# Routing logits with the small matrix held still, tables fetched a stage ahead, five shared batches first

## The diff under test

The routing matrix, padded from 8 to 32 columns, becomes the stationary operand; four batches go into the four column groups of 32, so that 16 products of 512 columns make all logits, with experts on the partitions. They are copied to SBUF by DVE and ACT in turn and turned by 16 transposes, after which the row maximum and the subtraction run in four parts. The shared weights and the tables are fetched in the normalization stage before; the stage of layer 2 with its 128 experts gets the same treatment for its two tables. Five shared batches instead of seven run ahead of the experts, with seven naming products after a batch instead of five, and eleven batches run behind.

```diff
-    EARLY = 7
+    EARLY = 5
...
-            pe.wait_ge(tables, 32)
-            for n in range(TT):
-                mm = nc.tensor.matmul(PO[:, 0, n * E8:(n + 1) * E8], tile_of(n), wr[:], start=True, stop=True)
-            mm.then_inc(logit, 1)
+            for k in range(4):
+                for j in range(4):
+                    mm = nc.tensor.matmul(PH[32 * j:32 * j + 32, k], wr[:], H[:, 4 * k + j], start=True, stop=True, tile_position=(0, 32 * j))
+                mm.then_inc(lt_made, 1)
+
+            def turn_logits(k):
+                pe.wait_ge(lt_here[k % 2], k // 2 + 1)
+                for t in range(NT):
+                    out = PO[:, k, t * P:(t + 1) * P] if k < 2 else PH[:, k - 2, t * P:(t + 1) * P]
+                    tr = nc.tensor.transpose(out, lgT[:, k, t * P:(t + 1) * P], net.ident[:])
+                tr.then_inc(logit, 1)
+
+            for k in range(4):
+                turn_logits(k)
...
             def shared_up(b):
+                if b == 0:
+                    pe.wait_ge(less_max, 1)
...
-            pe.wait_ge(s_loaded, 48)
             shared_up(0)
             rank()
             for b in range(1, EARLY):
                 shared_up(b)
                 shared_down(b - 1)
                 if b >= 2:
-                    for q in range(5 * (b - 2), min(5 * (b - 1), MAPS0)):
+                    for q in range(7 * (b - 2), min(7 * (b - 1), MAPS0)):
                         name_rows(q)
...
         @block.scalar
         def _(act):
-            act.wait_ge(less_max, 1)
-            nc.scalar.activation(p[:], p[:], ACT.Exp).then_inc(exped, 1)
+            for k in (1, 3):
+                act.wait_ge(lt_made, k + 1)
+                nc.scalar.activation(lgT[:, k], PH[:, k], ACT.Copy).then_inc(lt_here[1], 1)
             for g in range(TT // 4):
+                if g == 2:
+                    act.wait_ge(less_max, 1)
+                    nc.scalar.activation(p[:], p[:], ACT.Exp).then_inc(exped, 1)
                 act.wait_ge(turned, g + 1)
...
-            dve.wait_ge(logit, 1)
-            lg = PO[:, 0].rearrange("p (n e) -> p n e", e=E8)
-            link(nc.vector.tensor_reduce(mx[:], lg, AX, ALU.max))
-            nc.vector.tensor_tensor(p[:], lg, over(mx[:]), ALU.subtract).then_inc(less_max, 1)
+            for quad in range(4):
+                of = slice(16 * quad, 16 * quad + 16)
+                dve.wait_ge(logit, quad + 1)
+                m = mx[:, of].rearrange("p (j t) -> p j t", j=4)
+                link(nc.vector.tensor_reduce(m, logits_of(quad), AX, ALU.max))
+                ins = nc.vector.tensor_tensor(p[:, of].rearrange("p (j t) e -> p j t e", j=4), logits_of(quad), m.unsqueeze(3).broadcast_to([P, 4, NT, E8]), ALU.subtract)
+            ins.then_inc(less_max, 1)
...
-        with nc.cleanup_on_exit():
-            norm_phase(net, "n3b_", 3, 1)
-        with nc.cleanup_on_exit():
-            token_experts_phase(net)
...
+            def fetch_shared(sp, fetched):
+                sp.dma_start(net.f3_wr[:], d["f3_wr"]).then_inc(fetched, 16)
+                sp.dma_start(net.f3_kf[:], d["k_route"].rearrange("a p n -> p a n")).then_inc(fetched, 16)
+                sp.dma_start(net.f3_w1s[:], d["f3_w1"][0]).then_inc(fetched, 16)
...
+            with nc.cleanup_on_exit():
+                norm_phase(net, "n3b_", 3, 1, fetch=fetch_shared)
+            with nc.cleanup_on_exit():
+                token_experts_phase(net)
```

More of the change, by code:

```diff
@@ L1398, in sem @@
             return nc.alloc_semaphore("f2_" + n)
-        wg = sb("wg", [P, E128])
-        kf = sb("kf", [P, 2, P])
+        wg, kf = net.f2_wg, net.f2_kf
         tri, ones = sb("tri", [P, P], BF16), sb("ones", [P, P], BF16)
@@ L1437, in slot_experts_phase @@
         choice_rows = net.ybuf.rearrange("(c p t) n -> p c t n", c=2, p=P)
-        tables, we_loaded, consts, ch = sem("tables"), sem("we_loaded"), sem("consts"), sem("chain")
+        we_loaded, consts, ch = sem("we_loaded"), sem("consts"), sem("chain")
         logits, lg_out, turned, rowed, kept = sem("logits"), sem("lg_out"), sem("turned"), sem("rowed"), sem("kept")
@@ L1456, in _ @@
         def _(sp):
-            sp.dma_start(wg[:], d["f2_wg"]).then_inc(tables, 16)
-            sp.dma_start(kf[:], d["k_route"].rearrange("a p n -> p a n")).then_inc(tables, 16)
             for k in range(8):
@@ L1653, in link @@
                 dve.wait_ge(ch, n_chain[0])
-            dve.wait_ge(tables, 32)
             nc.vector.memset(ones[:], 1.0)
@@ L1786, in sem @@
             return nc.alloc_semaphore("f3_" + n)
-        wr = sb("wr", [P, E8])
-        kf = sb("kf", [P, 2, P])
+        wr, kf, w1s, w2s, bs = net.f3_wr, net.f3_kf, net.f3_w1s, net.f3_w2s, net.f3_bs
         tri, ones = sb("tri", [P, P], BF16), sb("ones", [P, P], BF16)
@@ L1817, in token_experts_phase @@
         rows = sb("rows", [P, TT, P])
-        w1s = sb("w1s", [P, F4 * P])
-        w2s = sb("w2s", [P, F4, P])
-        bs = sb("bs", [P, F4 + 1])
         w1e = sb("w1e", [P, E8, F4 * P + F4])
@@ L1837, in token_experts_phase, with logits_of @@
         PI = PT[:, 1, P:P + NH]
-        tables, s_loaded, e_loaded = sem("tables"), sem("s_loaded"), sem("e_loaded")
+        lgT = hid[:, 1]
+        def logits_of(k):
+            bank = PO[:, k] if k < 2 else PH[:, k - 2]
+            return bank.rearrange("p (t j e) -> p j t e", j=4, e=32)[:, :, :, 0:E8]
+        e_loaded = sem("e_loaded")
         consts, ch = sem("consts"), sem("chain")
-        logit, less_max, exped = sem("logit"), sem("less_max"), sem("exped")
+        lt_here = [sem("lt_here_dve"), sem("lt_here_act")]
+        lt_made, logit, less_max, exped = sem("lt_made"), sem("logit"), sem("less_max"), sem("exped")
         turned, rowed = sem("turned"), sem("rowed")
@@ L1875, in _ @@
         def _(sp):
[L1876 to L1880, removed]
             for e in range(E8):
@@ L2042, in _ @@
         def _(act):
-            act.wait_ge(less_max, 1)
-            nc.scalar.activation(p[:], p[:], ACT.Exp).then_inc(exped, 1)
+            for k in (1, 3):
+                act.wait_ge(lt_made, k + 1)
+                nc.scalar.activation(lgT[:, k], PH[:, k], ACT.Copy).then_inc(lt_here[1], 1)
             for g in range(TT // 4):
+                if g == 2:
+                    act.wait_ge(less_max, 1)
+                    nc.scalar.activation(p[:], p[:], ACT.Exp).then_inc(exped, 1)
                 act.wait_ge(turned, g + 1)
                 nc.scalar.activation(rows[:, 4 * g:4 * g + 4].rearrange("p t n -> p (t n)"), PT[:, g % 2], ACT.Copy).then_inc(rowed, 1)
-            act.wait_ge(s_loaded, 48)
             def shared_gelu(b):
@@ L2148, in over @@
                 return ap.unsqueeze(2).broadcast_to([P, TT, n])
-            dve.wait_ge(tables, 32)
+            for quad in (0, 2):
+                dve.wait_ge(lt_made, quad + 1)
+                nc.vector.tensor_copy(lgT[:, quad], PH[:, quad]).then_inc(lt_here[0], 1)
             iota = kf[:, 1, 0:E8]
@@ L2250, in _ @@
             address(1)
-            dve.wait_ge(s_loaded, 48)
             adds, shares = [0], [0]
@@ L2898, in more_layouts @@
     out["f1_ln"] = np.stack([a["L1_ffn_ln_g"].T, a["L1_ffn_ln_b"].T], 1)
-    out["f3_wr"] = a["L3_ffn_Wr"]
+    out["f3_wr"] = np.concatenate([a["L3_ffn_Wr"], np.zeros([P, 32 - E8], a["L3_ffn_Wr"].dtype)], 1)
     out["f3_b2"] = a["L3_ffn_bproj"]
@@ L2952, in build, with fetch_route, sb @@
                 wide_head_phase(net, "a2_", 2)
-        with nc.cleanup_on_exit():
-            norm_phase(net, "n2b_", 2, 1)
-        with nc.cleanup_on_exit():
-            slot_experts_phase(net)
+        with ExitStack() as own:
+            net.f2_wg = own.enter_context(nc.sbuf_tensor("f2_wg", [P, E128], F32))
+            net.f2_kf = own.enter_context(nc.sbuf_tensor("f2_kf", [P, 2, P], F32))
+            def fetch_route(sp, fetched):
+                sp.dma_start(net.f2_wg[:], d["f2_wg"]).then_inc(fetched, 16)
+                sp.dma_start(net.f2_kf[:], d["k_route"].rearrange("a p n -> p a n")).then_inc(fetched, 16)
+                return 2
+            with nc.cleanup_on_exit():
+                norm_phase(net, "n2b_", 2, 1, fetch=fetch_route)
+            with nc.cleanup_on_exit():
+                slot_experts_phase(net)
         with nc.cleanup_on_exit():
             heads16_phase(net, "a3_", 3, causal=False, rope=True, w_sum=False)
-        with nc.cleanup_on_exit():
-            norm_phase(net, "n3b_", 3, 1)
-        with nc.cleanup_on_exit():
-            token_experts_phase(net)
+        with ExitStack() as own:
+            def sb(n, shape):
+                return own.enter_context(nc.sbuf_tensor("f3_" + n, shape, F32))
+            net.f3_wr, net.f3_kf, net.f3_bs = sb("wr", [P, 32]), sb("kf", [P, 2, P]), sb("bs", [P, F4 + 1])
+            net.f3_w1s, net.f3_w2s = sb("w1s", [P, F4 * P]), sb("w2s", [P, F4, P])
+            def fetch_shared(sp, fetched):
+                sp.dma_start(net.f3_wr[:], d["f3_wr"]).then_inc(fetched, 16)
```

(9 more changed lines are left out.)

## The program it belongs to

```python
xf = x.reshape(Bb * Tt, C)
shared = new_gelu(xf @ Wfc_s + bfc_s) @ Wproj_s + bproj_s
logits = xf @ Wr                                   # 128 -> 8
probs = jax.nn.softmax(logits, axis=-1)
topk_p, topk_i = jax.lax.top_k(probs, TOP_K)
topk_p = topk_p / jnp.sum(topk_p, axis=-1, keepdims=True)
gate = gate.at[jnp.arange(N)[:, None], topk_i].add(topk_p)
for e in range(N_EXPERTS):
    h = new_gelu(xf @ Wfc[e] + bfc[e]) @ Wproj[e] + bproj[e]
    routed = routed + h * gate[:, e:e + 1]
return (shared + routed).reshape(Bb, Tt, C)
```

## The kernel as it stood

| what | value |
|---|---|
| time, median of 3 runs | 5757.93 us (5757.81 to 5766.5) |
| the profiled execution | 5767.75 us, span 5765.9 us |
| TensorE (PE) busy | 5074.1 us, 88% of the span |
| last stage | 5233 to 5766 us of the span |
| PE busy, granted clock, 5233 to 5263 | 27.23 of 30 us, 0.50 |
| PE busy, granted clock, 5285 to 5310 | 25.00 of 25 us, 1.00 |
| PE busy, granted clock, 5310 to 5335 | 25.00 of 25 us, 1.00 |
| PE busy, granted clock, 5450 to 5700 | 246.68 of 250 us, 0.99 |
| PE busy, granted clock, 5700 to 5766 | 42.19 of 66 us, 0.85 |

### Its profile

One profiled execution on the slowest core, in us unless ns is written; L12 is line 12 of the kernel. 1 busy time (PEld: TensorE's weight loads), 2 busy tenths in 40 slices (PEclk: granted clock), 3 DMA queues, 4 the chain that ended last, 5 costly groups with the idle time before them and its releaser, 6 DMA issues. The chain is left out here.

```text
span 5765.9 us, 106274 instructions
## 1 busy us (share of the span) xinstructions
PE 5074.1 (88%) x38604; PEld 2637.6 (46%) x38604; DVE 3496.2 (61%) x5697; ACT 3201.5 (56%) x7249; POOL 2337.4 (41%) x1954
## 2 busy tenths in 40 slices
PE   6999879988885899998889999897746999978998
PEld 2444334334442566664356666544421222225895
DVE  5787532277773566664356666446747999945444
ACT  2666643446674566665256666533522888873463
POOL 3333100122211788884078888400153232200766
PEclk7999989979997899999989999999855999997999
DMA  3343211133331000000100000000222233312222
GB/s 106 109 115 112 64 38 51 39 100 108 110 96 30 7 7 7 7 5 23 56 6 7 7 7 5 5 2 1 90 76 71 82 93 100 90 40 67 65 73 81
DMA packets 302987, 311.30 MB, mean 54 GB/s; under 512 B 74255, under 2 KB 244638, under 8 KB 300962
## 3 DMA queue, kind: packets, MB, share of 16 engines
q1 hardware_dynamic: 291362, 284.20, 17.1%
q0 software_dynamic: 11136, 20.59, 1.3%
HBM read 172.15 MB, written 123.99 MB: 51 GB/s over the span
## 5 line engine op out<-in xcount | busy, mean ns | idle before, releaser
L806 ACT ACTIVATE a_prob<-a_PB 128x512 f32<-128x512 f32 x2304 | 1253.1, 597 | 455.0 <-PE a_PB L648 341.0
L696 PE MATMUL a_PO<-a_prob,a_V 128*32 128x256 f32 (+3 forms) x8192 | 715.8, 422 | 22.6 <-ACT a_cn L779 22.3
L960 DVE TENSOR_REDUCE a_blocks<-a_PA 128x8 f32<-128x1024 f32 x512 | 602.2, 1215 | 38.8 <-PE a_PA L648 36.4
L963 DVE TENSOR_REDUCE a_neg<-a_PA 128x2 f32<-128x1024 f32 x512 | 591.0, 1213 | 34.7 <-PE a_PA L661 34.5
L661 PE MATMUL a_PA<-a_KS,a_QS 48*128 48x512 bf16 (+3 forms) x3072 | 471.4, 346 | 108.0 <-DVE a_blocks L960 67.1
L2679 DVE TENSOR_REDUCE f1a_neg<-f1a_PA 128x2 f32<-128x384 f32 (+1 forms) x512 | 267.1, 522 | 489.1 <-PE f1a_PA L2481 488.6
L2609 POOL TENSOR_TENSOR f1a_prob<-f1a_prob,f1a_inv 128x384 f32<-128x384 f32 (+1 forms) x512 | 395.4, 775 | 283.2 <-DVE f1a_inv L2683 283.2
L678 PE MATMUL a_PB<-a_QS,a_KS 51*128 51x512 bf16 (+3 forms) x3072 | 448.4, 329 | 56.6 <-ACT a_prob L806 55.0
L2573 ACT ACTIVATE f1a_pt<-f1a_PT 128x512 f32<-128x512 f32 (+1 forms) x512 | 278.7, 544 | 348.5 <-PE f1a_PT L2490 344.8
L2566 ACT ACTIVATE f1a_prob<-f1a_PA,f1a_neg 128x192 f32<-128x192 f32 (+1 forms) x1024 | 406.2, 405 | 67.9 <-DVE f1a_neg L2679 67.9
L661 PEld LDWEIGHTS a_PA<-a_KS,a_QS 48*128 48x128 bf16 x3072 | 123.7, 94 | 631.8 <-DVE a_blocks L960 197.3
(11 more groups left out here) (450 smaller groups left out, 10236.0 us busy)
## 6 DMA issues: line engine op xcount, KB each, us to landing
a_spill<-a_qkp SPq DMA_DIRECT2D x96, 384.0 KB, 3.1
a_QS<-a_spill SPq DMA_DIRECT2D x384, 96.0 KB, 2.5
a_KS<-a_spill SPq DMA_DIRECT2D x384, 96.0 KB, 2.5
a_spill<-a_qkp SPq DMA_DIRECT2D x96, 256.0 KB, 3.1
a_raw<-a_cn SPq DMA_DIRECT2D x192, 72.0 KB
a_spill<-a_qkp SPq DMA_DIRECT2D x96, 128.0 KB, 3.0
tokens_out<-f_y SPq DMA_DIRECT2D x78, 128.0 KB
a_heads<-a_raw SPq DMA_DIRECT2D x32, 256.0 KB, 3.3
```

The source lines that it names most:

```text
L696: mm = nc.tensor.matmul(PO[32 * j:32 * j + 32, first:last], V[:, par, t, 8 * e + pr], prob[:, k % st.ring, e, c + first - q0:c + last - q0 ...
L806: nc.scalar.activation(prob[:, k % st.ring, e], PB[:, ring_b.slot(0, ("b", s, e))], ACT.Exp, scale=scale).then_inc(pb_used, 1)
L960: nc.vector.tensor_reduce(to, of, AX, ALU.max).then_inc(pa_used, 1)
L963: nc.vector.tensor_reduce(neg[:, t, pr], PA[:, bank:bank + 2], AX, ALU.max, negate=True).then_inc(pa_used, 1)
```

## Timing with the edit

New time over old: 0.9943, so faster.

The kernel after takes 5728.82 us (median of 5 runs, 5722.25 to 5733.74), the kernel before 5760.55 us in the same comparison (median of 5, 5757.81 to 5766.5). The ratio is 0.9943, 95% interval 0.9928 to 0.9957, so 0.57% faster; the medians are 31.7 us apart.

A forecast was written before the change was run, and what follows sets the result against it. The prediction took TensorE's instruction order to set the last stage's end, with GpSimd's gathers taking over only for the last dozen us. Its terms, -18 - 12 + 10 - 2 = -22 us, gave 5736 us, range 5725 to 5748 us.

The forecast's parts named there:

- the logits: Head of the last stage: new column-group products, 7.8 us, replace 27.5 us; exponential 17 to 19 us earlier, summed as -18.
- the front batches: Ahead of the experts: two shared batches leave, 13.8 us of TensorE products; 12 us counted as gained.
- behind the experts: End of the last stage: two batches added at 8.9 us each, 17.8 us, about 8 given back; tail grows 10 us.
- layer 2's tables: Layer-2 expert stage: its tables, in the changed kernel, save about 2 us.
- The strongest way to a slower time: Short products leave TensorE at half clock; five front batches take 13.8 us each, 34 us more, near 5770 us; slower: 0.04.
- The tables: No wait for tables: TensorE starts about 2.5 us sooner in the last stage; layer 2 saves about 2 us.

## Looking back

### Why the prediction was right, and where its terms were off

The forecast was 22 us gained, 5736 us; measured were 31.7 us and 5728.82 us. The direction was right, the range of 5725 to 5748 us held the time, and the largest term, the logits, was right in its mechanism. All four terms were off in size, and one was wrong in its reasoning. The prediction summed -18 us at the head, -12 for the front batches, +10 behind the experts and -2 for layer 2's tables; the traces show -22.7, -9.4, +4.8 and -3.6, with 0.6 us more in the expert loop. One term promised too much and three too little, so a part of the errors cancelled, by luck, and the time still lies 7 us below the forecast.

**The main cause is the form of the logit products.** With the old form alone put back, and everything else left as changed, the last stage took 528.0 us instead of 506.7, and the whole kernel 5751.32 us instead of 5728.82: 21.3 us, against the 26.7 us that the stage gained. The old form loads a full token tile as weights for each product of 8 columns, 128 loads in 27.4 us; the new one keeps the routing matrix in place and streams 512 columns through it, 5.96 us for the products and about 2 us for turning the result back. The page TensorEngine Tiling (Array Packing) of the Trainium skill, under When to Use Tiling, names this pair of steps for a small free dimension: swap the stationary and the streaming operand, and tile the columns. The traces agree, with 5.96 us against 27.47 us. No run separates the two steps; four products of 512 columns with full-width weights take 3.43 us in the shared batches at a granted clock of 1.00, so 16 products without the column groups would take about 13.7 us, an estimate. The prediction put 7.8 us on the products, taking a price at half clock; they took 5.96 because the clock rose to 1.00 while they ran. The prediction's 17 to 19 us for the exponential were 20.8 us, the tables included, and the end of the ranking came 22.7 us earlier.

**The clock was no separate cause.** One could hold that the old products were dear only because the stage starts at half clock. With the old products moved behind work that ran at a granted clock of 1.00, they still took 24.35 us, and the clock fell to 0.50 while they ran. The page TensorE: Matmul & The Clock Gate of the Trainium skill, under The HAM clock gate, says that activity releases the throttle and ties the half clock to idleness. Here the two differ: the rows show TensorE busy for all of each 4.0 us stretch in which the grant was 0.50, and the measurement decides. The strongest way to a slower time, that the short new products would leave the five front batches at half clock, went the other way: the granted clock was 1.00 from 5226.9 to 5298.7 us, through all five batches.

**Two batches out of the front.** The prediction counted 12 us for this, 13.8 us of products less some waiting for VectorE, whose one-hot matrices feed the naming products that follow each batch. The trace gives 32.1 - 22.7 = 9.4 us, and with seven batches first again the experts started 9.2 us later. The 12 us held in the stretch that the prediction looked at: from the first shared product behind the ranking to the start of the last naming run, which follows all front batches, 62.6 us became 50.3. In it TensorE waits 0.46 us for a one-hot at the seventh product of each of two runs. What the prediction left out comes behind: from the start of the last naming run to the first expert product took 26.1 us before and 29.0 us after, and 25.8 us with seven batches first again. There the kernel after waits 2.34 us for a one-hot, and its granted clock is 0.50 for the last 23 us of the stretch, against the last 17 us in the kernel before. No run separates the wait from the clock.

**Two batches added behind the experts: this step was wrong.** The prediction priced an added batch at 8.9 us, a third of the 26.7 us that three batches took in the kernel before, so 17.8 us in all, and gave 8 us back at the end, a growth of 10 us. The stretch grew by 103.1 - 98.3 = 4.8 us, and by 6.5 us against the kernel with only the seven front batches put back, where it took 96.6 us. From the first shared product behind the experts to the end of the last, it was 78.0 us (5667.64 to 5745.60) before and 92.1 us (5623.84 to 5715.97) after, 7.1 us for each added batch. The three batches behind the average took 8.8, 7.1 and 10.8 us. In the last, TensorE waits for VectorE between two pairs (a pair is two token tiles whose gathered expert outputs are turned back and added); in the first, the opening products took 5.13 us instead of 3.44, at a granted clock that averaged 0.68. Both kernels have three such waits and two such slow batches in this stretch, so the added batches bring only their own products, 6.9 us, and a turn of one pair. And 9.4 us came back at the end, where the last batch used to be followed by six pairs in 20.3 us, the last of them waiting for gathers, and now by four in 10.9 us.

**The tables.** The prediction had 2.5 us for the last stage and 2 us for layer 2. Loading them inside the stages again delayed the first product by 2.6 us in the last stage and by 2.5 us in layer 2, and the end of the last stage by 3.6 us. From the kernel before to the kernel after, layer 2's first logit product came 3.6 us earlier, counted from the start of the normalization ahead of it.

The parts nearly add up: putting back the logits cost 21.3 us, the two batches 3.3 and the tables 3.6, together 28.2 us, against 26.7 us measured for the last stage with all three.

### What to carry to other kernels

When one operand of a product is a few columns wide, keep that operand in the array and stream the large one through it, even if the result then has to be turned back: here 128 weight loads in 27.4 us became 8 us with the transposes. Price added work by its own instructions at the place where it goes, and not by an average of its neighbours that holds their waits. Work that must be done sometime is cheapest in a stretch whose end waits for something else: two batches of 13.8 us made the stretch behind the experts only 4.8 to 6.5 us longer, since gathers had set its end.

### What was not expected of the hardware

With the old logits moved behind other work, TensorE's granted clock fell from 1.00 to 0.50 during back-to-back products of 8 columns, each with its own full weight load, with no idle time in the rows. That kernel was run once. With these products at the head of the stage it rose only behind them: it was 0.50 for all of their 27.4 us and averaged 0.76 in the 13.0 us of transposes that follow. In the kernel after it rose from 0.50 to 1.00 while products of 512 columns ran, between 5225 and 5226.9 us.

The stretch behind the experts repeats to 0.1 us where eleven batches lie in it (103.1, 103.1 and 103.2 us in three kernels). With nine batches, where gathers set the end, it took 98.3 and 96.6 us in two. And the time ahead of the layer-2 experts, with the same instructions in every kernel, moved by up to 6 us. A change of a few us is therefore better read from its own stage than from the whole.
